# Two products in place of three for the last correction row of a split-precision 3x3 convolution

## The edit

A third tensor `XS` is made from x. Its row r holds kernel row 2 of the tile that starts at r: the high part of x at column offset 0 in the lower 64 partitions, made by GpSimd, and at column offset 1 in the upper 64, made by ScalarE. One product over `XS` then covers taps 6 and 7, and one product over `XH` covers tap 8. `WC` has two matrices instead of three, and the waits for pieces count three marks per piece and engine instead of two.

```diff
-HI = 2
-LO = 2
+HI = 3
+LO = 3
...
-        WC = sb("WC", [P, 3, P], f32r)
+        WC = sb("WC", [P, 2, P], f32r)
...
+        XS = sb("XS", [P, CR, W], f32r)
...
                     nc.gpsimd.tensor_tensor(XL[0:C, lines], XF[:, lines], XH[0:C, lines].bitcast(f32),
                                             ALU.subtract).then_inc(lo_made, 1)
+                    low = slice(max(2, q * PSL), q * PSL + PSL)
+                    nc.gpsimd.tensor_copy(XS[0:C, low.start - 2:low.stop - 2], XF[:, low, 0:W]).then_inc(lo_made, 1)
...
                     nc.scalar.activation(XH[C:P, above - 1:q * PSL + PSL - 1], XF[:, above:q * PSL + PSL],
+                                         ACT.Copy).then_inc(hi_made, 1)
+                    low = slice(max(2, q * PSL), q * PSL + PSL)
+                    nc.scalar.activation(XS[C:P, low.start - 2:low.stop - 2], XF[:, low, 1:1 + W],
                                          ACT.Copy).then_inc(hi_made, 1)
...
-                                     (WC[0:C, :, cols], 6, banks[1][0:C, 0:3 * C])):
+                                     (WC[0:C, 0:1, cols], 6, banks[1][0:C, 0:C]),
+                                     (WC[C:P, 0:1, cols], 7, banks[1][0:C, C:2 * C]),
+                                     (WC[0:C, 1:2, cols], 8, banks[1][0:C, 2 * C:3 * C])):
...
-                for dc in range(3):
-                    last = nc.tensor.matmul(acc[:], WC[:, dc], XH[:, o + 2:o + 4, dc:dc + W], start=False, stop=(dc == 2))
-                last.then_inc(sums_made, 1)
+                nc.tensor.matmul(acc[:], WC[:, 0], XS[:, o:o + 2], start=False, stop=False)
+                nc.tensor.matmul(acc[:], WC[:, 1], XH[:, o + 2:o + 4, 2:2 + W], start=False,
+                                 stop=True).then_inc(sums_made, 1)
```

## What the kernel has to compute

```python
C = x.shape[1]                       # x is (4, 64, 256, 256), float32
xg = x.mean(axis=1, keepdims=True)   # and its sobel slopes: "terrain"
h = lrelu(bn_eval(conv(terrain, tfp_w1, tfp_b1), bn1_g, bn1_b))
flow_pref_logits = conv(h, tfp_w2, tfp_b2)
cur = flow_pref_logits
for _ in range(3):
    w = softmax(cur, axis=1)
    u = concatenate([w, flow_pref_logits], axis=1)
    d = lrelu(bn_eval(conv(u, fuc_w1, fuc_b1, pad=1), bn2_g, bn2_b))
    cur = cur + conv(d, fuc_w2, fuc_b2)
final_fw = softmax(cur, axis=1)
convergence = sigmoid(calculate_inflow(final_fw))
entropy = -sum(final_fw * log(final_fw + 1e-08), axis=1, keepdims=True) / log(8.0)
potential = conv(x, carver_w, carver_b, pad=1)      # 3x3, 64 -> 128 channels
gully, ridge = split(potential, 2, axis=1)
combined = concatenate([x, convergence * gully, entropy * ridge], axis=1)
return x + conv(combined, fusion_w, fusion_b)       # 1x1
```

## Baseline

| | |
|---|---|
| time, median of 3 runs | 3272.7 us (3268.5 to 3272.75) |
| the profiled execution's own time | 3266.57 us |
| its span | 3264.8 us |
| granted TensorE clock, mean | 0.985 |
| PE busy | 3070.9 us (94%) |
| PEld busy | 2144.9 us (66%) |
| DVE busy | 2484.1 us (76%) |
| ACT busy | 2093.8 us (64%) |
| POOL busy | 1818.2 us (56%) |

### Profiler output for the unedited kernel

How to read it: one execution, slowest core, us unless ns; L and a number is a source line. 1 busy time by engine, 2 the same in 40 slices (tenths; PEclk the granted TensorE clock), 3 DMA queues, 4 the chain that set the end, 5 groups by cost and what they waited for, 6 DMA issues and landing times.

```text
span 3264.8 us, 46781 instructions
## 1 busy us (share of the span) xinstructions
PE 3070.9 (94%) x14016; PEld 2144.9 (66%) x14016; DVE 2484.1 (76%) x4185; ACT 2093.8 (64%) x3567; POOL 1818.2 (56%) x2624
## 2 busy tenths in 40 slices
PE   0566999999999999999999999999999999999999
PEld 0233776667767776677767677677776777777777
DVE  5135787888878887888878888888877777877775
ACT  1346666667667666766666666667666666766543
POOL 3634666566565656655665655665564445444443
PEclk9879999999999999999999999999999999999999
DMA  5313555555555555555555556555544444454564
GB/s 149 108 44 85 126 132 135 121 129 134 127 127 130 131 127 126 132 136 125 128 128 127 129 132 137 121 128 133 133 104 107 110 102 107 109 113 104 123 126 106
DMA packets 282441, 394.35 MB, mean 121 GB/s; under 512 B 32416, under 2 KB 257296, under 8 KB 257520
## 3 DMA queue, kind: packets, MB, share of 16 engines
q1 hardware_dynamic: 280800, 388.82, 51.6%
q10 hardware_dynamic: 1392, 2.55, 0.3%
HBM read 278.84 MB, written 69.21 MB: 107 GB/s over the span
## 4 chain that ended last, share of the span: by engine, by line
PE 88%; ACT 3%; DVE 3%; issue 3%; DMA 1%; POOL 1%; ACTq 0%; SPq 0%; DVEq 0%; POOLq 0%
PE PP L1101 31%; PE CP L1037 14%; PE PP L1103 10%; PE PP L1105 10%; PE TP L1083 7%; PE HP L1051 4%; PE PX L1095 4%; PE OP L1067 3%; PE HP L1047 2%; PE HP L1006 2%; PE HP L1002 1%; DMA XO<-in_tfp 1%; ACT HD L694 1%; DVE PX L880 0%; DVE T L877 0%
## 5 line engine op out<-in xcount | busy, mean ns | idle before, releaser
L1101 PE MATMUL PP<-XL,WA 128*128 128x512 f32 x4608 | 1160.2, 396 | 0.0
L1101 PEld LDWEIGHTS PP<-XL,WA 128*128 128x128 f32 x4608 | 869.9, 189 | 193.9 <-issue 1.0
L639 POOL TENSOR_TENSOR XL<-XO,XH 64x774 fp32r<-64x774 f32 x384 | 715.2, 1863 | 30.8
L1037 PE MATMUL CP<-WT,K 128*128 128x512 f32 x1024 | 562.2, 631 | 31.7 <-ACT LC L779 20.2
L757 ACT ACTIVATE SZ<-PX 64x512 f32<-64x512 f32 x512 | 304.7, 595 | 438.4 <-DVE PX L880 431.7
L877 DVE SCALAR_TENSOR_TENSOR T<-PP,cbias,CB 128x512 f32<-128x512 f32 x512 | 378.6, 740 | 262.4 <-PE PP L1105 259.7
L580 POOL COPY WW<-HW 128x256 f32<-128x256 f32 x256 | 104.2, 407 | 746.3 <-DMA HW<-E 746.3
L637 POOL CAST XH<-XO 64x774 fp32r<-64x774 f32 x384 | 318.1, 829 | 235.8 <-PE PP L1105 233.6
L1103 PE MATMUL PP<-XH,WB 128*128 128x512 f32 x1536 | 443.1, 396 | 0.0
L1105 PE MATMUL PP<-XH,WC 128*128 128x512 f32 x1536 | 442.6, 396 | 0.0
L938 DVE TENSOR_TENSOR XO<-PX,SZ 64x512 f32<-64x512 f32 x512 | 350.1, 684 | 115.4 <-ACT SZ L757 106.0
(11 more groups left out here) (144 smaller groups left out, 3942.0 us busy)
## 6 DMA issues: line engine op xcount, KB each, us to landing
CB<-ce_maps SPq DMA_DIRECT2D x256, 512.0 KB, 6.9
XO<-in_x SPq DMA_DIRECT2D x120, 576.0 KB, 5.9
out<-XO SPq DMA_DIRECT2D x128, 512.0 KB, 4.4
XC<-in_x SPq DMA_DIRECT2D x112, 512.0 KB, 4.0
HW<-E SPq DMA_DIRECT2D x512, 56.0 KB, 1.9
HW<-E SPq DMA_DIRECT2D x512, 7.5 KB, 2.0
HL<-LE SPq DMA_DIRECT2D x128, 56.0 KB, 2.2
LC<-in_x SPq DMA_DIRECT2D x5, 1024.0 KB, 14.1
```

What stands on the lines that cost most here:

```text
L639: nc.gpsimd.tensor_tensor(XL[0:C, lines], XF[:, lines], XH[0:C, lines].bitcast(f32), ALU.subtract).then_inc(lo_made, 1)
L1037: nc.tensor.matmul(CP[:], K1[:, 1 if tile[0] == "lc" else 0, :], WT[:, n % 2], start=True, stop=True).then_inc(conv_made, 1)
L1101: nc.tensor.matmul(acc[:], WA[:, tap], XL[:, o + dr:o + dr + 2, dc:dc + W], start=(tap == 0), stop=False)
```

## Expected

The prediction took TensorE to bound the kernel where the change acts. From 3272.7 us it took 147.5 for 512 removed products and added 22 for longer waits on ScalarE, giving 3147 us, range 3120 to 3195.

## Timing with the edit

Change in run time: -0.91%.

The changed kernel takes 3239.3 us (median of 4 runs, 3236.4 to 3244.8) against 3271.5 us before: a ratio of 0.9909, 95% interval 0.9891 to 0.9926. It is 32 us faster. The forecast was 3147 us, 125 us faster, and the time lies outside its range of 3120 to 3195.

What follows compares the result with a forecast made beforehand.

Steps and rivals of the forecast that it cites:

- what the copies themselves last: 384 new copies on each engine: ScalarE gains 384 x 0.797 = 306 us, GpSimd 384 x 0.829 = 318 us.
- 147.5 us for the removed products: Lower row's three products: 442.6 us in 1536 instructions, 0.288 us each; 512 fewer save 147.5 us, counting in full.
- 22 us for what the other engines' queues take back: Added in the sum, 3272.7 - 147.5 + 22, beside waits of TensorE for ScalarE expected to grow 20 to 30 us.
- a third copy ahead of the readings of PSUM: In six of eight slots ScalarE, working in order, has a third copy ahead of reading banks SZ, TP and HP.
- growth of TensorE's waits for HD: Waits for ScalarE's activations, 22.5 and 20.7 us in hidden and second layers, grow by 20 to 30 us.
- ScalarE's load in a busy slot, 5.5 us: Slots with copy, group, soft and hidden layer take ScalarE about 5.5 us; it lags, catching up in two slots without pieces.
- a slot of 5.2: The slot shrinks from about 5.5 us to 5.2, and ScalarE's load rises from 69% to about 84%.
- GpSimd's load at 75%: In the middle stretch GpSimd, busy 243.47 of 400 us before, comes to about 75%; not directly on the path.

## Review

### Why the prediction was too optimistic

The change made the kernel 32 us faster (3271.5 to 3239.3) where 125 were forecast. The main cause is ScalarE's new copy into XS, which stands in that engine's queue ahead of results that TensorE waits for: by itself it takes back 45 us. The forecast was right that the kernel gets faster and about what the copies themselves last, and wrong in both terms of its sum: 147.5 us for the removed products, which are worth 120, and 22 us for what the other engines' queues take back, which came to some 89. A slot below is one round of the kernel's loop, with one tile's products; its work repeats every eight slots, which are counted 0 to 7.

**What a removed product is worth (27 us of the error).** The forecast divided the busy time of the three-product group by its count, 0.288 us, and came to 147.5 us; the text ahead of it says that this quotient is what one instruction adds. That is wrong. The group's union ends with the modelled tail of its last product, which the next group overlaps. A longer group of the same shape in the page before shows it, beside the 442.6 us of the group of three:

```profile
L1101 PE MATMUL PP<-XL,WA 128*128 128x512 f32 x4608 | 1160.2, 396 | 0.0
```

Per tile nine products cover 1160.2 / 512 = 2.266 us and three cover 0.864. Six more products add 1.402 us, so one adds 0.234, and 512 are worth 120 us. The runs agree: with both copies left out and two products kept, an ordinary block of eight tiles is 1.88 us shorter than before (46.89 to 45.01 us), 0.235 per product; with one product more per tile in the kernel before it is 1.90 us longer, and that whole kernel takes 112 us more. So this term was too large from the start, and no wait is to blame for it. The Trainium skill, "Perfetto Trace Analysis", section "Identifying the Most-Contended Engine", states that matmul busy share is no good measure of how close TensorE is to roofline, because matmuls are pipelined. The trace agrees that they are, and that the share says little: the mean of one product is 396 ns, while the next starts 0.234 us later, and TensorE's busy share went from 94% to 92% while its share of the chain went from 88% to 56%.

**What stands ahead in ScalarE's queue (45 us, the main cause).** The forecast named this mechanism (a third copy ahead of the readings of PSUM) and added 20 to 30 us for it and everything else, as growth of TensorE's waits for HD, the hidden layer's result, and D, the input of the second layer. ScalarE's copy alone costs 45 us with GpSimd's in place (3194.5 us without it, 3239.3 with it) and 53 us without GpSimd's (3165.3 to 3218.0). It is order and not load: with the same copy moved to the end of its slot, behind the activations for TensorE, the kernel took 3195.4 us, as good as with the copy gone. The step that failed is the estimate of what the delayed queue costs. It set ScalarE's load in a busy slot, 5.5 us, against a slot of 5.2, an overhang to be made good in the two slots of eight that have no copies. The slot was misread: an ordinary block of eight is 46.89 us before the change and 45.01 without copies, 5.86 and 5.63 us per slot, so by such a sum there would be no overhang at all. What counts is when one particular activation ends. TensorE waits for HD at the end of slot 7, and for LC, ScalarE's reading of the logits' convolution in slot 3, before the next tile; both stand behind the copies. Those two slots are 7.16 and 5.11 us long against 6.77 and 4.72 without the copy, and longer than before the change (7.01 and 4.95) with one product fewer. The other six slots lose nothing. Of the 53 us, 39 lie in the 43 ordinary blocks before the last eight (1976.5 us with the copy, 1937.5 without). In the changed kernel TensorE waits for HD 47 times, 43.2 us, where it was 14 times and 22.5 us before, and for LC 68 times against 12. The waits for D stayed at 20.0 us against 20.7. So the waits for HD and D together did grow by 20 us (43.2 to 63.2), the lower end of the forecast; the failed step is that they were taken for the whole cost. Waits for LC (20.2 to 29.7 us), for rows from GpSimd (8.3 to 17.9) and others grew as well. And a listed wait is less than what it costs, as it is counted from the modelled end of the product before: the 52 waits for LC between 500 and 2900 us come to 8.1 us, 0.16 each, while slot 3 became 0.39 us longer by the copy.

**GpSimd's copy (21 to 29 us).** The forecast put GpSimd's load at 75% and gave its copy no price; that is the second thing missing from its 22 us. Left out alone it brings 3218.0 us, 21 us less; added alone to the kernel without copies it costs 29 us. In ordinary blocks it costs nothing: 43 of them take 1937.1 us with it and 1937.5 without. It costs in the 12 blocks in which GpSimd also computes squared slopes for the terrain, 593.7 us against 577.2, and in the last eight, 300.2 against 293.8. In a block of that kind, in the kernel with GpSimd's copy alone, the timeline reads (LW holds the logits' rows that TensorE transposes next):

```profile
535.00 1.01 POOL L643 CAST XS<-XO 64x768 fp32r<-64x768 f32 x1
...
535.97 0.39 POOL L579 COPY LW<-LE 128x256 f32<-128x256 f32 x1
...
536.31 0.39 POOL L581 COPY LW<-HL 128x256 f32<-128x256 f32 x1
...
536.77 0.21 POOL L585 COPY LW<-LW 128x32 f32<-128x32 f32 x1
...
536.92 0.21 POOL L589 COPY LW<-LW 128x32 f32<-128x32 f32 x1
...
537.27 0.63 PE L1089 MATMUL TP<-ID,LW 128*128 128x128 f32 x4 [1.52 <-POOL LW L589]
```

The third copy stands ahead of the rows of LW, and TensorE waits 1.52 us for them. Such waits came to 8.6 us between 500 and 2900 us, against 1.5 without the copy; that these waits, and what follows from them, make up the 16.5 us is likely, but no run isolates it, nor from what the copy's memory traffic may cost in such a block.

**What the shorter slot lays bare (about 15 us).** Even without any copy the kernel gained 105 us and not 120. By the blocks of the two traces the lack is in the 12 slope blocks, which became 6.7 us shorter where 12 x 1.88 = 22.6 were due, and in the last eight, 10.1 us shorter and not 15. In the slope blocks ScalarE and GpSimd have extra work, and TensorE's waits for HD between 500 and 2900 us rose from 11.6 us to 16.0; in the last eight the small network runs out and the slots are shorter. These two add up to 21 us, as the traces show single executions and the times are medians. This is read from the traces and was not tried by itself. The stretch ahead of the first tile is longer too: the first main product starts at 321.9 us before the change, at 325.9 without copies and at 335.3 in the changed kernel. Of those 13.4 us, 3.6 are a longer wait for the first load (40.1 us against 36.5), which the change does not touch; for the rest the cause stays open.

**Ruled out.** Memory traffic of the copies as a general cost: with ScalarE's copy made later in the slot its loss is gone, and in ordinary blocks GpSimd's alone costs nothing. The zeros that stand in XS where a copy is left out: with ScalarE's copy made and moved the time is the same as with that half zero (3195.4 and 3194.5 us). The clock is a small follower: after 400 us of the span the granted clock was at 1.2 GHz for 38 us in the changed kernel and 15 us in the kernel before, and at 2.4 GHz else. By an estimate that costs at most half the difference, some 12 us. Apart from the end of the span it fell around waits of TensorE of 1.6 to 3.6 us, in the blocks with slope work and in the last ones; some such waits were there before the change. An example from the changed kernel:

```profile
1701.75 0.60 PE L1091 MATMUL TP<-ID,WW 128*128 128x128 f32 x4
1704.09 0.46 PE L1075 MATMUL OP<-ID,KT 64*128 64x64 f32 x4 [1.74 <-ACT KT L728]
...
1704.81 3.77 PE L1109 MATMUL PP<-XL,WA 128*128 128x512 f32 x9
```

```profile
1700.00:1709.00 9.00, 7.26 (x27) 4.69 (x24) 4.50 (x7) 8.01 (x12) 8.78 (x12) 0.81 0.93 198
```

After 1.74 us of waiting for ScalarE the nine products take 3.77 us, and the mean granted clock of the window is 0.81, that is 1.2 GHz for a part of it and 2.4 for the rest; at full clock, in a stretch without a wait, they take 2.26. The Trainium skill, "TensorE: Matmul & The Clock Gate", section "What's actually happening", says that the clock is gated by how busy the array has been lately; the trace agrees, with its 0.81 behind that wait.

The account, in us: 120 for the products, less 15 for chains laid bare, less 74 for the two copies, is 31; measured were 32. It closes by construction, as 15 and 74 are themselves differences between the times of the runs. The shares of the clock and of the stretch ahead of the first tile lie within these terms.

### What to carry to other kernels

Price a pipelined product by the distance between starts, or by the difference of two groups of different length, and never by a group's busy time over its count: here that made 147 us out of 120. When work is added to an engine that is not the bottleneck, look not at its load but at which of its later instructions the bottleneck waits for within the same slot, and put the new work behind them: the same 384 copies cost 45 us in front and nothing measurable behind. And check the rare blocks with extra work by themselves, since a mean over a long stretch hides them.

### What the runs showed that was not expected

Copies that cost nothing in an ordinary block cost 16.5 us over 12 special ones (GpSimd's). The cost of the two copies depends on how much work TensorE has beside them: 74 us beside two products, 35 beside three. And a kernel of which two slots in eight got longer still got faster, since the six others kept their 0.21 to 0.25 us each.
